# Expert stage of a cross-attention and mixture-of-experts layer: 256-row units in single buffers in place of pairs in double buffers

**Trace summary.** The page is one execution under the profiler, slowest core; times in us unless marked ns, Lnnn a source line. Parts: engine busy times, 40 slices in busy tenths (PEclk is TensorE's granted clock), DMA queues, the critical chain, the costliest instruction groups (busy, mean ns, idle before and its releaser), DMA issues. The chain is left out here.

```text
span 1090.3 us, 22110 instructions
## 1 busy us (share of the span) xinstructions
PE 888.2 (81%) x6904; PEld 744.5 (68%) x6905; DVE 812.7 (75%) x1544; ACT 354.3 (32%) x737; POOL 609.3 (56%) x507
## 2 busy tenths in 40 slices
PE   2888989988899988308897998998997988979990
PEld 1455555555555555207887997987997987979980
DVE  4687899999999996586767568658668658686650
ACT  1244444444444443203332222323232323322320
POOL 1455655656556555336566557557557566566552
PEclk9799999999999998558999999998999999999995
DMA  7001111111111110221324333332432424322331
GB/s 221 10 21 30 30 33 39 29 29 29 30 37 34 29 33 27 87 67 36 98 45 107 55 54 82 71 58 40 107 52 43 109 45 107 55 38 50 60 54 24
DMA packets 75845, 60.08 MB, mean 55 GB/s; under 512 B 44425, under 2 KB 70809, under 8 KB 74777
## 3 DMA queue, kind: packets, MB, share of 16 engines
q0 software_dynamic: 20160, 28.24, 15.4%
q1 hardware_dynamic: 50776, 26.58, 8.5%
q10 hardware_dynamic: 4864, 4.75, 1.3%
HBM read 37.13 MB, written 22.42 MB: 55 GB/s over the span
## 5 line engine op out<-in xcount | busy, mean ns | idle before, releaser
L478 POOL DMA_INDIRECT out<-y,idx_s x104 | 169.5, 1629 | 175.7 <-DMA out<-y,idx_s 151.5
L425 POOL TENSOR_TENSOR kbd<-kt,hmask 128x1024 f32<-128x1024 f32 x64 | 122.1, 1929 | 73.8 <-ACT kt L553 73.8
L638 ACT CAST h_hi<-hf 128x512 fp32r<-128x512 f32 x104 | 64.5, 620 | 288.0 <-DVE hf L987 253.5
L1209 PE MATMUL b_gate<-xh,w_hi 128*128 128x256 f32 x416 | 129.6, 311 | 33.2 <-DVE xl L944 14.9
L468 POOL DMA_INDIRECT gat<-rows,idx_g x108 | 119.1, 1103 | 52.7 <-issue 39.9
L1209 PE MATMUL b_gate<-xh,w_lo 128*128 128x256 f32 x416 | 122.6, 295 | 0.0
L1209 PE MATMUL b_gate<-xl,w_hi 128*128 128x256 f32 x416 | 122.5, 295 | 0.0
L1209 PE MATMUL b_up<-xh,w_hi 128*128 128x256 f32 x416 | 120.8, 290 | 0.0
L1209 PE MATMUL b_up<-xl,w_hi 128*128 128x256 f32 x416 | 120.5, 290 | 0.0
L1209 PE MATMUL b_up<-xh,w_lo 128*128 128x256 f32 x416 | 120.1, 289 | 0.0
L1224 PE MATMUL b_down<-w_hi,h_hi 128*128 128x256 f32 x416 | 118.1, 284 | 1.9 <-DVE h_lo L971 1.8
(11 more groups left out here) (165 smaller groups left out, 2253.4 us busy)
## 6 DMA issues: line engine op xcount, KB each, us to landing
w_raw<-w_ffn SPq DMA_DIRECT2D x8, 1536.0 KB, 6.5
rows<-x1n SPq DMA_DIRECT2D x32, 128.0 KB, 1.8
out<-acc SPq DMA_DIRECT2D x32, 128.0 KB, 1.8
cm<-ctx_t SPq DMA_DIRECT2D x64, 48.0 KB, 1.9
acc<-x ACTq DMA_DIRECT2D x1, 2048.0 KB, 12.3
gat<-rows,idx_g POOLq DMA_INDIRECT x108
out<-y,idx_s POOLq DMA_INDIRECT x104
acc<-x ACTq DMA_DIRECT2D x1, 1536.0 KB, 6.8
```

The costliest lines, as they stand in the source:

```text
L425: l = nc.gpsimd.tensor_tensor(kbd[p][:, b], kt[p][:, :, b, :].unsqueeze(2).broadcast_to([P, KD, HG, KEYS]), hmask[:].unsqueeze(1).unsqueez ...
L478: nc.gpsimd.indirect_dma_start(out, bass.IndirectOffsetOnAxis(idx_s[u.par][:, s:s + 1], 0), y[u.par][:, s, :], None, compute_op=ALU.add).t ...
L638: nc.scalar.copy(h_hi[u.par][:, 2 * half:2 * half + 2, :], hf[half][:]).then_inc(h_hi_done, 1)
L1209: l = te.matmul(b[:, 0, mm * UNIT:(mm + 1) * UNIT], w[wp][:, o:o + P], xs[u.par][:, k, :], start=first, stop=(k == KD - 1 and w is w_lo))
```

**Timings so far.**

| what | value |
|---|---|
| median of 3 timed executions | 1090.55 us (1089.28 to 1092.16) |
| span of the profiled execution | 1090.3 us |
| TensorE matmul busy | 888.2 us (81%) |
| VectorE busy | 812.7 us (75%) |
| GpSimd busy | 609.3 us (56%) |
| ScalarE busy | 354.3 us (32%) |
| attention and routing, then expert stage | about 0 to 500 us, then to the end |

**Task.**

```python
x = x + xattn(_layernorm(x), ctx_1024, ...)
x = x + ffn(_layernorm(x), router_w, gate_w, up_w, down_w)

def ffn(hidden_states, ...):
    probs = softmax(x @ router_w.T)
    w = _top_p_weights(probs, 0.9)          # 0 where an expert is not kept
    for e in range(8):
        g = silu(x @ gate_w[e].T)           # 256 -> 512
        u = x @ up_w[e].T
        y = g * u @ down_w[e].T             # 512 -> 256
        out = out + y * w[:, e:e + 1]
```

**Patch.** A block becomes one unit of 256 rows; an expert has at least two units, which stand outside the loop, and each further unit is one turn of the loop. The list of an expert is padded up to 256 rows. Most double buffers become single; only the gate and up halves keep two. On TensorE, the second half of down of the unit before stands between the two halves of gate and up, and the first half of down behind them. VectorE makes the whole of the lists (with f16 compares) and splits all the weights' low parts after the first expert; ScalarE weighs the result and copies the row weights; GpSimd issues only the DMAs, the two adds of a unit one right behind the other.

```diff
-BLOCK = 2 * UNIT
-BLOCKS = TOKENS // BLOCK
-RUN = 4
-BT = BLOCK // P
...
+        gat = sb("gat", [P, UT, ROW])
+        xh = sb("xh", [P, KD, UNIT], f32r)
+        xl = sb("xl", [P, KD, UNIT], f32r)
+        wcol = sb("wcol", [P, LISTED, EXPERTS])
+        idx_g = sb("idx_g", [P, UT], mybir.dt.int32)
+        idx_s = sb("idx_s", [P, UT], mybir.dt.int32)
+        h_hi = sb("h_hi", [P, MT, UNIT], f32r)
+        h_lo = sb("h_lo", [P, MT, UNIT], f32r)
...
+                for n in range(FIXED):
+                    unit(Unit(front + n), e, e - 1 if n == 0 else e, par_e, 1 - par_e if n == 0 else par_e,
+                         n if more else None, front)
+                here = eng.value_load(counts[0:1, bass.ds(e, 1)], min_val=FIXED, max_val=UNITS)
+                with eng.Fori(0, (UNITS - FIXED) // RUN) as run:
+                    with eng.If(run * RUN + FIXED < here):
                         with eng.Fori(0, RUN) as k:
-                            with eng.If(run * RUN + (k + 1) < here):
-                                for par in (0, 1):
-                                    unit(Unit(front + (run * RUN + (k + 1)), par), e, e, par_e, par_e, False)
+                            with eng.If(run * RUN + (k + FIXED) < here):
+                                unit(Unit(front + (run * RUN + (k + FIXED))), e, e, par_e, par_e, None, front)
...
+                    pool.wait_ge(xt_ps, u.t)
+                    pool.wait_ge(wcol_done, u.t)
...
+            def add_rows(u):
                 pool.wait_ge(y_done, u.t + 1)
-                if not (s == 0 and u.first(1)):
-                    pool.wait_ge(added, (UT * u.t + s) * 16)
+                if not u.first(1):
+                    pool.wait_ge(added, UT * u.t * 16)
                 held()
-                nc.gpsimd.indirect_dma_start(out, bass.IndirectOffsetOnAxis(idx_s[u.par][:, s:s + 1], 0),
-                                             y[u.par][:, s, :], None, compute_op=ALU.add).then_inc(added, 16)
-            def unit(u, e, e_before, wp, wp_before, spare):
-                if spare:
-                    low_places(e + 2, wp, u.par)
+                for s in range(UT):
+                    nc.gpsimd.indirect_dma_start(out, bass.IndirectOffsetOnAxis(idx_s[:, s:s + 1], 0),
+                                                 y[:, s, :], None, compute_op=ALU.add).then_inc(added, 16)
+            def unit(u, e, e_before, wp, wp_before, spare, front):
                 gather(u.ahead(2))
-                if not u.first(2):
-                    add_rows(u.back(2), 1)
-                if spare and u.par:
-                    rest_weights(pool, e + 1, 1 - wp, (2,))
                 if not u.first(1):
-                    add_rows(u.back(1), 0)
-            gather(Unit(0, 0))
-            low_places(1, 1, 0)
-            gather(Unit(0, 1))
+                    add_rows(u.back(1))
...
+                    act.wait_ge(up_ps, 2 * u.t)
...
+            def weigh(u, e):
+                act.wait_ge(down_ps, u.t + 1)
+                act.wait_ge(wcol_done, u.t + 1)
+                if not u.first(1):
+                    act.wait_ge(added, UT * u.t * 16)
+                nc.scalar.copy(idx_s[:], listed[:, bass.ds(UT * u.t, UT)])
+                for s in range(UT):
+                    by = wcol[:, bass.ds(UT * u.t + s, 1), bass.ds(e, 1)].rearrange("p s e -> p (s e)")
+                    l = nc.scalar.activation(y[:, s, :], b_down[s][:, 0, 0:D], ACT.Copy, scale=by)
+                l.then_inc(y_done, 1)
+            def unit(u, e, e_before, wp, wp_before, spare, front):
+                free = None if isinstance(e, int) and e == 0 else front
+                half_tanh(u, 0)
+                leading_inner(u, 0)
+                if not u.first(1):
+                    weigh(u.back(1), e_before)
+                row_weights(u.ahead(1))
+                if spare is not None:
+                    split_weights(e + 1, 1 - wp, (0,) if spare == 0 else (2,), free)
+                half_tanh(u, 1)
+                leading_rows(u.ahead(1))
+                leading_inner(u, 1)
+                if spare == 0:
+                    split_weights(e + 1, 1 - wp, (1,), free)
...
             def low_places(e, par):
+                dve.tensor_tensor(in_low[par][:].rearrange("p t (a b) -> p t a b", b=2), of(low2, e, P),
+                                  in_twos(low_iota[:], P), ALU.is_equal).then_inc(low_done, 1)
...
+                gated(u, 0)
+                rest_inner(u, 0)
+                if spare == 0:
+                    low_places(e + 2, wp)
+                if spare == 1:
+                    rest_weights(ve, e + 1, 1 - wp, (1,))
+                gated(u, 1)
+                rest_rows(u.ahead(1))
                 rest_inner(u, 1)
-                row_weights(u.ahead(1))
+                if spare == 0:
+                    tile_places(e + 2, wp)
+                    numbers_there(e + 2, wp)
+                    rest_weights(ve, e + 1, 1 - wp, (0,))
+                if spare == 1:
+                    rest_weights(ve, e + 1, 1 - wp, (2,))
+                    fill_list(e + 2, wp, in_front(ve, e + 2))
...
             def gate_up(u, wp, half):
-                pe.wait_ge(xl_done, u.t + 1)
+                if half == 0:
+                    pe.wait_ge(xh_done, u.t + 1)
                 for which, b, sm_ in ((0, b_gate[half], gate_ps), (1, b_up[half], up_ps)):
                     if not u.first(1):
                         pe.wait_ge(hf_done, 2 * u.t + half - 1)
                     for mm in range(2):
                         m = 2 * half + mm
-                        first = True
+                        o = which * WPART + m * P
+                        to = b[:, 0, mm * UNIT:(mm + 1) * UNIT]
                         for k in range(KD):
-                            o = which * WPART + k * INNER + m * P
-                            for w, xs in ((w_hi, xh), (w_hi, xl), (w_lo, xh)):
-                                l = te.matmul(b[:, 0, mm * UNIT:(mm + 1) * UNIT], w[wp][:, o:o + P],
-                                              xs[u.par][:, k, :], start=first, stop=(k == KD - 1 and w is w_lo))
-                                first = False
+                            hi = w_hi[wp][:, o + k * INNER:o + k * INNER + P]
+                            lo = w_lo[wp][:, o + k * INNER:o + k * INNER + P]
+                            te.matmul(to, hi, xh[:, k, :], start=(k == 0), stop=False)
+                            te.matmul(to, lo, xh[:, k, :], start=False, stop=False)
+                        if half == 0 and which == 0 and mm == 0:
+                            pe.wait_ge(xl_done, u.t + 1)
+                        for k in range(KD):
+                            hi = w_hi[wp][:, o + k * INNER:o + k * INNER + P]
+                            l = te.matmul(to, hi, xl[:, k, :], start=False, stop=(k == KD - 1))
                     l.then_inc(sm_, 1)
-            def down(u, wp):
-                pe.wait_ge(h_lo_done, 2 * u.t + 2)
-                if not u.first(1):
+            def down(u, wp, half):
+                pe.wait_ge(h_lo_done, 2 * u.t + 1 + half)
+                if half == 0 and not u.first(1):
                     pe.wait_ge(y_done, u.t)
                 for s in range(UT):
-                    first = True
-                    for k in range(MT):
+                    for k in (2 * half, 2 * half + 1):
                         o = 2 * WPART + k * D
                         for h, w in ((h_hi, w_hi), (h_hi, w_lo), (h_lo, w_hi)):
-                            l = te.matmul(b_down[u.par][:, 0, s * D:(s + 1) * D], h[u.par][:, k, s * P:(s + 1) * P],
-                                          w[wp][:, o:o + D], start=first, stop=(k == MT - 1 and h is h_lo))
-                            first = False
-                l.then_inc(down_ps, 1)
-            def unit(u, e, e_before, wp, wp_before, spare):
+                            l = te.matmul(b_down[s][:, 0, 0:D], h[:, k, s * P:(s + 1) * P], w[wp][:, o:o + D],
+                                          start=(k == 0 and h is h_hi and w is w_hi), stop=(k == MT - 1 and h is h_lo))
+                l.then_inc(down_ps if half else first_down_ps, 1)
+            def unit(u, e, e_before, wp, wp_before, spare, front):
                 pe.wait_ge(w_lo_done, 3 * (e + 1))
                 gate_up(u, wp, 0)
+                if not u.first(1):
+                    down(u.back(1), wp_before, 1)
                 transpose_rows(u.ahead(1))
                 gate_up(u, wp, 1)
-                if not u.first(1):
-                    down(u.back(1), wp_before)
-            transpose_rows(Unit(0, 0))
+                down(u, wp, 0)
+                if spare == 1:
+                    make_list(e + 2, wp)
```

More of the change, by code:

```diff
@@ L19 @@
 UT = UNIT // P
-BLOCK = 2 * UNIT
-BLOCKS = TOKENS // BLOCK
-RUN = 4
-BT = BLOCK // P
+UNITS = TOKENS // UNIT
+FIXED = 2
+RUN = 7
 ROW = D + EXPERTS
-LISTED = (EXPERTS * BLOCKS + BLOCKS + 2) * BT
-LA, LB = 8, 16
+LISTED = (EXPERTS * UNITS + UNITS + 2) * UT
```

(207 more changed lines are left out.)

100 lines of the change are left out of this document (39 added, 61 removed).

**Effect.** Run time went down by 3.2%.

The changed kernel takes 1057.49 us, the median of four runs (1050.69 to 1061.47), against 1091.36 us for the kernel before in the same comparison. The ratio is 0.9675 with a 95% interval of 0.9633 to 0.9717: faster by 3.3%.

The account below looks back on a forecast made before the run. TensorE was taken to bound the expert stage: 48 x (9.1 + 1.6) = 514 us, 51 less than 565; with 8 from the tail, 1090.5 - 51 - 8 = 1031 us, 8 times in 10 between 1000 and 1070.

Parts of the forecast that it names:

- Fewer units: Expert stage: rounding lists to 256 rows, not 512, removes 4 of 52 units if every second expert's last half block is empty.
- The tail: After the last matmul, about 26 us: issuing the last adds together should save about 8 us.
- Each has slack within a unit on my reading of the order: Expert stage: gather, add and weigh can leave double buffers, the gather being issued most of a unit ahead; no cost counted.
- GpSimd's list products and the wait between two adds: GpSimd, 151.5 us in all: removing them was said not to shorten TensorE's path except at the end.
- The border of a turn: TensorE at loop borders in the expert stage: 1.6 us idle kept in each of 48 units.
- The matmuls of a unit: TensorE in the expert stage: 76 matmuls of 0.120 us each, about 9.1 us a unit.

**Why the prediction was right on the way and off in the sum.**

The forecast was 1031 us (1000 to 1070), 59.5 us under the kernel before. The measured 1057.5 us is faster, in the range, and the saving 34 us. The main cause of the gain is that four units of padding fell away (a unit is 256 rows of one expert's list). All else in the change came to nothing on balance, because a closed chain of waits around the single result buffer y made each unit longer, and the forecast did not see that chain.

**Fewer units: right, and the main cause.** The forecast took 4 of 52 units away, by an estimate that every second expert has an empty half block. No row of the kernel before showed how full the lists are, so that it was exactly four is luck; that the padding shrinks is not. The matmul groups show 384 / 8 = 48 units. With the lists padded to 512 rows again, and nothing else changed, the new kernel takes 1094.08 us, 1.0014 times the kernel before (0.9990 to 1.0038): the measured gain of 3.3% is these four units and nothing else on balance.

**The tail: right.** The forecast took 8 us from the end; from the last matmul to the end it fell from 24.7 to 16.3 us. Before, the last adds were issued one at a time, with some 3 us of waiting between two; now the two adds of a unit are issued 1.9 us apart. The Trainium skill, "Perfetto Trace Analysis", section "DMA Instruction — SWDGE (GPSIMD)", says that the profiler's end of such a DMA is the end of writing descriptors and not of moving data. The trace agrees: an add's slice is 1.6 us long, and from its issue to its landing the median is 3.8 us.

**"Each has slack within a unit on my reading of the order": this step failed.** It was said of the gather, the weighing and the add, whose buffers became single. For the gathered rows and for h_lo it held: TensorE's listed waits in the stage name neither. For the weighed rows y it did not. The step looked at each single buffer by itself, and at TensorE's order, and not at the closed path through ScalarE, GpSimd and the add's landing. Weigh, copy the row weights, issue two gathers, issue two adds, land, weigh again: a ring of 10.5 us, against 9.0 us that TensorE needs for a unit at full clock. Moving one 0.2 us copy on ScalarE (the row weights) ahead of the weighing takes the gathers out of this path. With nothing else changed, the turn falls to 8.99 us, the wait of TensorE for the weighed rows from 32.0 to 8.7 us, and the kernel to 1000.38 us. So the ring cost 57 us, more than the change gained. With the copy moved and the lists padded to 512 rows again, 52 units as before, the kernel takes 1034.02 us, 0.9454 times the kernel before (0.9429 to 0.9480): without the ring the rest of the change gains by itself.

**GpSimd's list products and the wait between two adds "lie off TensorE's path except at the end": this step failed too.** In the expert stage of the kernel before, TensorE waited 20.5 us in 13 places for gathered rows and 6.4 us in 6 places for a list product of GpSimd, and the forecast had read neither of these waits. The four longest waits for rows, 12.8 us together, follow gathers that GpSimd issued right behind a list product: one product began at 826.12 us and took 3.63 us, the gathers were issued at 829.90 and 831.48 us, and TensorE went on at 834.39 us after 3.55 us of waiting. In the stage of the changed kernel both waits are gone. They had been 26.9 us, against 32.0 us that the wait for the weighing brought. What moving the products would save by itself was not run.

**The border of a turn: the wrong mechanism for the right idle time.** The forecast kept 1.6 us idle in each unit, since there would be a loop border at nearly every unit. TensorE's idle time in the stage is 74.9 us, 1.56 a unit, but 32.0 of it is the wait for the weighing, so that the size fits is luck. Turns as such cost nothing that shows: with the copy moved, turns of one unit come every 8.99 us, and from 600 to 620 us TensorE is busy 20.00 of 20.00 us, at a granted clock of 1.00. The border that costs is the end of an expert: seven waits of 2.3 to 5.0 us there make up most of the 24.3 us without a visible releaser (13.4 us before), and they are longer the more turns of the loop are skipped, by some 0.8 us each. With the lists padded to 512 rows, where four of the seven experts take one turn more, the waits behind these four fall by 0.77 to 0.82 us and the others change by at most 0.05 us.

**The matmuls of a unit: mis-sized.** The forecast took 9.1 us, from a window in which the granted clock was 0.97. Over the whole stage TensorE was busy 506.4 / 52 = 9.74 us a unit before and 475.8 / 48 = 9.91 after, at a mean clock of 0.95, the matmuls that make the lists included. This 0.8 us in each of 48 units is 38 us, and by number it is the whole miss of the stage (550.8 us against 514). It was offset in the forecast's view of the kernel before, where 1.8 us a unit were taken for idle and the listed waits of TensorE hold 61.8 us, 1.2 a unit. With the copy moved the busy time falls to 459.1 us, 9.57 a unit, at a clock of 0.97.

**The start: left out.** The first gate matmul comes 10.0 us earlier, which the forecast did not have. About half of it is the first list. Its last operation on VectorE ended at 482.4 us, 8.9 us after the first began; now they take from 469.5 to 473.2, 3.6 us.

**What to carry to other kernels.**

When buffers go from two to one, follow the closed path from a buffer's write to its release through every engine's program order, and compare its length with the turn of the bottleneck engine; a wait that looks harmless for each buffer alone can close a ring. On an in-order engine, put the short operation that releases a transfer ahead of the one that waits for another transfer to land. And price a change that removes units by adding the units back: here that showed that the whole rebuild, apart from padding, was worth nothing until one copy had moved.

**What the runs showed of the hardware.**

On VectorE an f16 compare, whose inputs and output all have two neighbouring elements as their last dimension, makes 4096 elements a partition in 2.29 us, as long as the f16 product of 2048 took before, with one input broadcast along its last dimension. The rows of the changed kernel and then of the kernel before, from the view of one tile (min/median/max in ns):

```profile
L893 DVE TENSOR_TENSOR in_low<-low,low_iota x9: 2283/2287/2292, 469.5 to 930.4; 128x4096 f16<-128x4096 f16 x9
```

```profile
L1003 DVE TENSOR_TENSOR in_low<-in_a,in_b x2: 2278/2281/2284, 480.1 to 488.5; 128x2048 f16<-128x2048 f16 x2
```

The Trainium skill, "VectorE: DVE Perf Modes", section "What auto-detection actually checks", says that a double rate is taken when every tensor is 16-bit with a step of plus or minus one; the two rows agree, though they differ in the operation (compare and product) as well.

VectorE stood still while GpSimd ran a tensor operation. In the kernel before, over the first list, VectorE and then GpSimd:

```profile
475.69 4.53 DVE L912 TENSOR_TENSOR in_high<-in_high,steps_s 128x1024 f16<-128x1024 f16 x1
```

```profile
474.69 4.45 POOL L448 TENSOR_TENSOR in_low<-in_a,in_b 128x2048 f16<-128x2048 f16 x1 [10.57 <-DVE in_b L899]
```

The same VectorE operation takes 1.22 us alone (its minimum); here it took 4.53 and ended 1.1 us after GpSimd's did. The low parts of the inner activations (h_lo, one VectorE subtraction for each half of a unit) show it too: a median of 682 ns and a longest of 5139 before, and nothing over 754 ns after the change, when GpSimd issues only DMAs in the expert loop. The 14 of them that took over 0.9 us all lay beside a tensor operation of GpSimd and ended 0.5 to 0.6 us after it. The mean fell from 1116 to 693 ns, 44 us of VectorE's time over 104 operations. TensorE waited for h_lo itself only once, for 1.8 us; how much of its other waits came from this was not traced. The Trainium skill, "GPSIMD Engine Reference", section "8. Key points", says that GpSimd contends with VectorE's instructions that have two SBUF inputs, which both of these are. GpSimd's DMA issues did not hold h_lo up here.
